# Spectral convolution with KAN layers: modes split over the partition halves, mixing on 64x32 parts of the TensorE array

### Which function is being tuned?

```python
def spectral_conv2d(x, w1, w2):
    b, c, h, w = x.shape                       # 16, 64, 128, 128; MODES = 16
    x_ft = jnp.fft.rfft2(x)
    out_ft = jnp.zeros((b, c, h, w // 2 + 1), dtype=jnp.complex64)
    out_ft = out_ft.at[:, :, :MODES, :MODES].set(jnp.einsum('bixy,ioxy->boxy', x_ft[:, :, :MODES, :MODES], w1))
    out_ft = out_ft.at[:, :, -MODES:, :MODES].set(jnp.einsum('bixy,ioxy->boxy', x_ft[:, :, -MODES:, :MODES], w2))
    return jnp.fft.irfft2(out_ft, s=(h, w))
x1 = spectral_conv2d(v, w1_r + 1j * w1_i, w2_r + 1j * w2_i)       # v = group_norm(x)
x2 = jnp.einsum('bchw,oc->bohw', v, conv_w) + conv_b[None, :, None, None]
y = kan_linear(kan_linear(x1 + x2 ...))                           # over the channels of each pixel
return x + gelu(y)
```

### What was edited?

The modes are no longer copied: row frequencies 0 to 8 are kept on partitions 0 to 63 and 8 to 16 on partitions 64 to 127, written there by the along-w products, whose two halves use the column halves of the array. Mixing then contracts over 64 channels, real and imaginary part of the weights one after the other into the same PSUM place, on 64x32 parts of the array: the two row halves hold two row frequencies, the four column parts four column frequencies. There are 16 steps of 64 products (128 instructions) instead of 32 steps of 16 (32 instructions). VectorE makes three blocks per step (-imaginary, real, imaginary). ScalarE copies 128 partitions and issues the stores itself, in pieces of 1 KB; the layout of the modes in DRAM and the loads of the inverse stage follow. The mixing weights of the positive frequencies are loaded at the end of the forward block, the others at the start of the joint block of statistics and mixing, into the space of the images.

```diff
@@ -34,10 +34,14 @@
 NU = 2 * MODES + 1
 CH_GRP = 8
 N_GRP = C // CH_GRP
-MIX_ROWS = 8
-MIX_BUFS = 3
-MIX_CHUNKS = 2 * MODES // MIX_ROWS
-S_BANK = 8
+
+
+SH = MODES // 2
+PLACES = SH + 1
+
+MIX_O = 16
+MIX_M = 2 * B
+MIX_Q = MODES // 4
 
...
@@ -65,7 +69,7 @@
     ai = 2 * np.pi * np.outer(kx, h) / H
 
     inv_h = np.stack([np.stack([np.cos(ai), np.sin(ai)], 1), np.stack([-np.sin(ai), np.cos(ai)], 1)], 1)
-    inv_h = inv_h.reshape(4 * MODES, 2, H)
+    inv_h = inv_h.transpose(1, 0, 2, 3).reshape(4 * MODES, 2, H)
 
     weight = np.where(ky == 0, 1.0, 2.0)[:, None] / (H * W)
     inv_w = np.concatenate([weight * c.T, -weight * s.T], 0)
...
@@ -82,7 +86,7 @@
 
 def build(nc, x, w1_r, w1_i, w2_r, w2_i, conv_w, conv_b, k1_base, k1_spline, k1_scaler,
           k2_base, k2_spline, k2_scaler, dft_h, dft_w, inv_h, inv_w, pick, ident, out):
-    modes_dram = nc.dram_tensor("modes_scratch", [2 * MODES, 2 * B, MODES * C], F32, kind="Internal").ap()
+    modes_dram = nc.dram_tensor("modes_scratch", [2 * MODES, 4, 2, B, MIX_Q * C], F32, kind="Internal").ap()
     rows_dram = nc.dram_tensor("rows_scratch", [B, H, 2 * MODES * C], F32, kind="Internal").ap()
 
...
@@ -108,35 +112,32 @@
 
 def first_half(nc, t):
 
+    prepare_weights(nc, t)
     with ExitStack() as ctx:
         def sb(name, shape):
             return ctx.enter_context(nc.sbuf_tensor(name, shape, F32))
 
-        modes = sb("modes", [P, NS, 2, 2 * MODES, B])
+        modes = sb("modes", [P, PLACES, 2, 2 * MODES, B])
         stats = sb("stats", [P, B, G, 6])
-        t = dict(t, modes=modes, stats=stats)
-        prepare_weights(nc, t)
+
+        big = sb("big", [P, 4, C * W])
+        rs_signed = sb("rs_signed", [P, 2, B])
+        mix_loaded = [[ctx.enter_context(nc.semaphore(f"mix_loaded{g}{part}")) for part in range(2)] for g in range(2)]
+        t = dict(t, modes=modes, stats=stats, big=big, rs_signed=rs_signed, mix_loaded=mix_loaded)
         forward(nc, t)
-        with ExitStack() as inner:
-
-
-            t["rs_signed"] = inner.enter_context(nc.sbuf_tensor("rs_signed", [P, 2, B], F32))
-            t["mix_w"] = [inner.enter_context(nc.sbuf_tensor(f"mix_w{i}", [P, C, MIX_ROWS, MODES], F32))
-                          for i in range(MIX_BUFS)]
-
-            t["modes_doubled"] = [inner.enter_context(nc.semaphore(f"modes_doubled{i}")) for i in range(2)]
-            t["mix_loaded"] = [inner.enter_context(nc.semaphore(f"mix_loaded{k}")) for k in range(MIX_CHUNKS)]
-            statistics(nc, t)
-            mix_modes(nc, t)
-
-
-def load_mix_part(nc, t, k, part, o0, n_o):
-
-
-    half, rows = k // (MODES // MIX_ROWS), k % (MODES // MIX_ROWS) * MIX_ROWS
-    src = ((t["w1_r"], t["w1_i"]), (t["w2_r"], t["w2_i"]))[half][part]
-    nc.sync.dma_start(t["mix_w"][k % MIX_BUFS][part * C:(part + 1) * C, bass.ds(o0, n_o)],
-                      src[:, bass.ds(o0, n_o), rows:rows + MIX_ROWS, :]).then_inc(t["mix_loaded"][k], 16)
+        statistics_and_mix(nc, t)
+
+
+def load_mix_weights(sp, t, dst, g, part):
+
+
+
+    src = ((t["w1_r"], t["w1_i"]), (t["w2_r"], t["w2_i"]))[g][part]
+    for o0 in range(0, C, MIX_O):
+        for half in range(2):
+            x0 = SH * (half if g == 0 else 1 - half)
+            sp.dma_start(dst[half * C:(half + 1) * C, o0:o0 + MIX_O, :, :],
+                         src[:, o0:o0 + MIX_O, x0:x0 + SH, :]).then_inc(t["mix_loaded"][g][part], 16)
 
 
 def place(j):
...
@@ -323,7 +324,8 @@
             return ctx.enter_context(nc.semaphore(name))
 
         HALF = CH_GRP // 2
-        img = sb("img", [P, 2, C, W])
+        img = big[:, 0:2, :].rearrange("p i (c w) -> p i c w", w=W)
+        weights = big[:].rearrange("p i (o x k) -> p i o x k", x=SH, k=MODES)
         flat = [sb(f"flat{i}", [P, HALF, W]) for i in range(2)]
         freq = sb("freq", [P, 2, NU, C])
         dft_h_sb = sb("dft_h_sb", [P, C])
@@ -331,7 +333,7 @@
         eye = sb("eye_all", [P, P])
         along_h = [ctx.enter_context(nc.psum_tensor(f"along_h{i}", [P, HALF, W], F32)) for i in range(2)]
         turned = [ctx.enter_context(nc.psum_tensor(f"planes{i}", [P, HALF, P], F32)) for i in range(2)]
-        along_w = [ctx.enter_context(nc.psum_tensor(f"along_w{i}", [C, S_BANK, 2, 2 * MODES], F32)) for i in range(3)]
+        along_w = ctx.enter_context(nc.psum_tensor("along_w", [P, PLACES, 2, 2 * MODES], F32))
         img_loaded = [[sem(f"img_loaded{p}{k}") for k in range(N_GRP)] for p in range(2)]
...
@@ -369,17 +371,18 @@
                         sp.wait_ge(stats_ready, 2 * N_GRP * b2 + (N_GRP * (par - 2) + k + 1))
                         sp.sem_inc(seen_by_sp, 1)
                         load(par, 2 * b2 + par, k)
+            for part in range(2):
+                load_mix_weights(sp, t, weights[:, 2 + part], 0, part)
 
         @block.vector
         def _(dve):
             def keep(b):
 
                 dve.wait_ge(along_w_done, b + 3)
-                for i in range(3):
-                    n = min(S_BANK, NS - S_BANK * i)
+                for s0, s1 in ((0, SH), (SH, PLACES)):
                     ins = nc.vector.tensor_copy(
-                        modes[0:C, S_BANK * i:S_BANK * i + n, :, :, bass.ds(b, 1)].rearrange("p s g m b -> p (s g m) b"),
-                        along_w[i][:, 0:n, :, :].rearrange("p s g (m b) -> p (s g m) b", b=1))
+                        modes[:, s0:s1, :, :, bass.ds(b, 1)].rearrange("p s g m b -> p (s g m) b"),
+                        along_w[:, s0:s1, :, :].rearrange("p s g (m b) -> p (s g m) b", b=1))
                 ins.then_inc(modes_kept, 1)
 
             def image(b, b2, par):
@@ -422,12 +425,16 @@
             def w(b, par):
                 pe.wait_ge(freq_ready, N_GRP * b + (N_GRP + 2))
                 pe.wait_ge(modes_kept, b + 1)
-                for s in range(NS):
-                    dst = along_w[s // S_BANK][:, s % S_BANK, :, :].rearrange("p g m -> p (g m)")
-                    ins = nc.tensor.matmul(dst, freq[:, par, s, :], dft_w_sb[:, 0, :], start=True, stop=(s == 0))
-                    if s > 0:
-                        ins = nc.tensor.matmul(dst, freq[:, par, MODES + s, :], dft_w_sb[:, 1, :],
-                                               start=False, stop=True)
+                for j in range(PLACES):
+                    for part in range(2):
+                        for half in range(2):
+                            s = half * SH + j
+                            if part == 1 and s == 0:
+                                continue
+                            ins = nc.tensor.matmul(
+                                along_w[half * C:(half + 1) * C, j, :, :].rearrange("p g m -> p (g m)"),
+                                freq[:, par, part * MODES + s, :], dft_w_sb[:, part, :], start=(part == 0),
+                                stop=(part == 1 or s == 0), skip_group_check=True, tile_position=(0, half * C))
                 ins.then_inc(along_w_done, 1)
 
             def image(b, b2, par, before=True):
...
-def statistics(nc, t):
-
-
-    modes, stats = t["modes"], t["stats"]
+def statistics_and_mix(nc, t):
...
+        parts = big[:].rearrange("p i (o x k) -> p i o x k", x=SH, k=MODES)
+        mix_w = [[parts[:, 2], parts[:, 3]], [parts[:, 0], parts[:, 1]]]
+
+        NRM, MXD = MODES * 3 * B, 2 * MIX_Q * C
+        spare = stats[:].rearrange("p b g k -> p (b g k)")
+        normed = [spare[:, u * NRM:(u + 1) * NRM].rearrange("p (k r b) -> p k r b", r=3, b=B) for u in range(2)]
+        mixed = [spare[:, 2 * NRM + u * MXD:2 * NRM + (u + 1) * MXD].rearrange("p (h f) -> p h f", h=2)
+                 for u in range(2)]
+        ps = [ctx.enter_context(nc.psum_tensor(f"mix_ps{u}", [P, 2, MM], F32)) for u in range(2)]
+        normed_ready, mix_done, mix_kept = sem("normed_ready"), sem("mix_done"), sem("mix_kept")
+        stored = [sem(f"mix_stored{u}") for u in range(2)]
+        seen_by_act = sem("mix_seen_by_act")
         block = ctx.enter_context(nc.Block())
 
         @block.sync
         def _(sp):
             sp.dma_start(pick_sb[:], t["pick"]).then_inc(pick_loaded, 16)
-            for k, ss in enumerate((slice(0, S_BANK), slice(S_BANK, NS))):
-
-                for part in range(2):
-                    src = modes[0:C, ss, :, part * MODES:(part + 1) * MODES, :]
-                    dst = modes[C:P, ss, :, (1 - part) * MODES:(2 - part) * MODES, :]
-                    sp.dma_start(dst.rearrange("p s g k b -> p (s g) (k b)"),
-                                 src.rearrange("p s g k b -> p (s g) (k b)")).then_inc(t["modes_doubled"][k], 16)
-                for part in range(2):
-                    load_mix_part(nc, t, k, part, 0, C)
+            for part in range(2):
+                load_mix_weights(sp, t, mix_w[1][part], 1, part)
 
         @block.tensor
         def _(pe):
...
+            pe.sem_inc(mix_done, 2)
+            for g in range(2):
+                for part in range(2):
+                    pe.wait_ge(t["mix_loaded"][g][part], 32 * (C // MIX_O))
+                for x in range(SH):
```

(124 more changed lines are left out.)

### What does the profiler show before the change?

The page is one execution under the profiler, slowest core; times in us unless marked ns, Lnnn a source line. Parts: engine busy times, 40 slices in busy tenths (PEclk is TensorE's granted clock), DMA queues, the critical chain, the costliest instruction groups (busy, mean ns, idle before and its releaser), DMA issues.

```text
span 3942.7 us, 102047 instructions
## 1 busy us (share of the span) xinstructions
PE 3777.6 (96%) x37098; PEld 2804.4 (71%) x37098; DVE 3545.2 (90%) x3979; ACT 3421.6 (87%) x3528; POOL 110.8 (3%) x132
## 2 busy tenths in 40 slices
PE   4995988999999999999999999999999999999998
PEld 2553944777777777777777777777777777777775
DVE  5774127999999999999999999999999999999996
ACT  1541227999999999999999999999999999999996
POOL 0000000000000000000000000000000000000000
PEclk9997999999999999999999999999999999999999
DMA  5996862322222332222222222322223222222322
GB/s 148 271 246 117 154 196 74 70 69 69 61 61 69 69 69 65 62 63 69 69 69 64 61 65 69 69 69 63 61 66 69 69 69 60 61 69 69 69 64 49
DMA packets 325155, 333.00 MB, mean 84 GB/s; under 512 B 86656, under 2 KB 255360, under 8 KB 323072
## 3 DMA queue, kind: packets, MB, share of 16 engines
q1 hardware_dynamic: 306688, 265.40, 24.9%
q0 software_dynamic: 18432, 67.12, 10.8%
HBM read 239.90 MB, written 88.08 MB: 83 GB/s over the span
## 4 chain that ended last, share of the span: by engine, by line
PE 83%; DVE 0%; issue 0%; ACT 0%; POOL 0%; POOLq 0%; ACTq 0%; DVEq 0%
PE l_ps L1092 78%; PE y_ps L1079 3%; PE y_ps L1071 2%; DVE cube2l L968 0%; DVE cube3r L968 0%; ACT above L1007 0%; ACT offset L1022 0%; ACT size L1018 0%; ACT S L1011 0%; ACT below L1015 0%; DVE cube1r L968 0%; DVE cube1l L968 0%; DVE cube0l L968 0%; ACT L1011 0%; DVE cube0r L968 0%
## 5 line engine op out<-in xcount | busy, mean ns | idle before, releaser
L1022 ACT ACTIVATE offset<-size 128x1024 f32<-128x1024 f32 x1280 | 1241.2, 1045 | 8.1
L1092 PE MATMUL l_ps<-S,kan_w 64*64 64x512 f32 x2048 | 358.2, 592 | 8.0 <-issue 8.0
L968 DVE SCALAR_TENSOR_TENSOR cube0r<-below,offset 128x1024 f32<-128x1024 f32 x256 | 312.1, 1219 | 58.5 <-ACT offset L1022 57.7
L1092 PE MATMUL l_ps<-below,kan_w 64*64 64x512 f32 x2048 | 359.2, 591 | 0.0
L1092 PE MATMUL l_ps<-cube3r,kan_w 64*64 64x512 f32 x2048 | 357.4, 589 | 0.8 <-DVE cube3r L968 0.8
L1092 PE MATMUL l_ps<-cube0r,kan_w 64*64 64x512 f32 x2048 | 358.0, 590 | 0.0
L1092 PE MATMUL l_ps<-cube0l,kan_w 64*64 64x512 f32 x2048 | 357.5, 589 | 0.0
L1092 PE MATMUL l_ps<-cube1l,kan_w 64*64 64x512 f32 x2048 | 357.5, 589 | 0.0
L1092 PE MATMUL l_ps<-cube1r,kan_w 64*64 64x512 f32 x2048 | 357.5, 589 | 0.0
L1092 PE MATMUL l_ps<-cube3l,kan_w 64*64 64x512 f32 x2048 | 357.4, 589 | 0.1
L1092 PE MATMUL l_ps<-inner_cube,kan_w 64*64 64x512 f32 x2048 | 357.4, 589 | 0.0
(11 more groups left out here) (129 smaller groups left out, 8106.6 us busy)
## 6 DMA issues: line engine op xcount, KB each, us to landing
img<-in_x_dram SPq DMA_DIRECT2D x128, 512.0 KB, 6.8
x_ring<-in_x_dram SPq DMA_DIRECT2D x256, 256.0 KB, 4.0
act_out<-in_x_dram POOLq DMA_DIRECT2D x128, 512.0 KB, 6.8
out_dram<-act_out SPq DMA_DIRECT2D x128, 512.0 KB, 2.6
rows_scratch<-rows SPq DMA_DIRECT2D x16, 1024.0 KB, 6.2
rows_t<-rows_scratch SPq DMA_DIRECT2D x512, 32.0 KB, 5.5
mix_w<-in_spec_w_r_dram SPq DMA_DIRECT2D x2, 2048.0 KB, 24.9
mix_w<-in_spec_w_i_dram SPq DMA_DIRECT2D x2, 2048.0 KB, 33.6
```

The source lines that it names most:

```text
L968: nc.vector.scalar_tensor_tensor(out=cube[q][side][:], in0=distance[layer][:], scalar=EDGE - KNOTS[q], in1=offset[layer][q][:], op0=ALU.mi ...
L1022: nc.scalar.activation(offset[layer][q][:], size[layer][:], ACT.Square, bias=-KNOTS[q]).then_inc(offset_ready[layer], 1)
L1092: ins = nc.tensor.matmul(dst[cols, r * MM:(r + 1) * MM], kan_w[layer][rows_, f, :], src[rows_, n * MM:(n + 1) * MM], start=(f == 0), stop= ...
```

### What were the times without the change?

| | before |
|---|---|
| time, median of 3 runs | 3949.87 us (3949.63 to 3950.17) |
| the profiled execution: time, span | 3944.76 us, 3942.7 us |
| busy share of the span: PE, PEld, DVE, ACT | 96%, 71%, 90%, 87% |
| forward transforms, about 42 to 342 us: PE busy, granted clock, DMA share | 274.21 us, 1.00, 0.86 |
| statistics, 342 to 400 us | 11.03 us, 0.58, 1.09 |
| mixing, 400 to 521 us | 114.13 us, 0.95, 0.67 |
| inverse along the rows, 521 to 620 us | 70.12 us, 0.86, 0.70 |
| last stage, 620 to 3942 us | 3299.23 us, 1.00, 0.28 |

### What was predicted before the run?

The prediction took TensorE to set the end almost throughout, with a stall after the forward transforms. Its terms, -34.5 - 46 - 13 + 4 = -89.5 us, take 3949.9 to about 3860 us, range 3825 to 3910.

### Did it help?

The kernel now needs 2.7% less time.

The kernel takes 3841.84 us (median of 4 runs, 3838.24 to 3846.30) against 3949.75 us before: ratio 0.9732, 95% interval 0.9719 to 0.9746, 107.9 us less.

| stage | before, us | after, us | difference |
|---|---|---|---|
| until the forward block is left | 343.0 | 321.6 | -21.4 |
| statistics, to the first mixing product | 57.2 | 22.5 | -34.7 |
| first mixing product to the inverse stage | 121.2 | 75.3 | -45.9 |
| inverse stage, to the first product of the last stage | 83.5 | 88.7 | +5.2 |
| last stage | 3337.9 | 3336.3 | -1.6 |

A forecast was written before the change was run, and what follows sets the result against it.

The forecast's parts named there:

- The gap between statistics and mixing: Before the first normalised row: the stall from copies queued behind weight loads goes, about 34.5 us less, the surest term.
- Mixing, predicted -46: Mixing products: 2,048 instructions on overlapping array parts at 33 ns each, 68 us, 46 us less.
- the shared strided read (55 ns): Mixing: four parts reading the same partitions share the read's rate, 55 ns each, nothing won, kernel about 3905 us.
- Along-w, predicted -13: Forward along-w products alternating between column halves: gain between nothing (weight loads bind) and half (29 us), taken as 13.
- The inverse stage, predicted +4: Inverse stage: loading spectra in 1 KB pieces, four transfers per pair instead of two, may cost 4 us.
- The way to slower that the prediction feared: Mixing: no overlap on the strided read, 227 us, 110 more; kernel about 4022 us; chance of slower 0.06.

### Why the prediction had the time right, and which of its steps were wrong

The kernel became faster by 107.9 us (3949.75 to 3841.84, ratio 0.9732), where 89.5 were predicted. The main cause is that products on different parts of the TensorE array overlap: the mixing products keep TensorE busy for 33.7 us instead of 114.1, the along-w products for 37.3 instead of 65.0. The second is that the weights are in place when the statistics end. In the profiled executions, 98.2 us apart, mixing is worth 45.9 us, the gap ahead of it 34.7, the forward block 21.4, and the inverse stage gives 5.2 us back. The total came out near the forecast partly by luck: in mixing two wrong steps cancel, and the cost forecast for the inverse stage came, but from another cause.

**The gap between statistics and mixing, predicted -34.5, measured -34.7 us.** The prediction read its size from the trace: statistics done at 364.7 us, first normalised row at 399.3. After, 342.5 and 342.8 us. It put the wait down to copies behind weight loads; what ended it was the end of the block, which was left 0.7 us after SyncE had issued the last weight load, at 398.27 us. With the early weights loaded late again, 24.6 us of the gap came back and 10 did not: the early load is the larger part, the copies and the block boundary the smaller.

**Mixing, predicted -46, measured -45.9 us, but by two wrong steps that cancel.** The prediction put 33 ns on each of 2,048 instructions, as products on 64x64 parts of the last stage had shown, 68 us in all, and gave the shared strided read (55 ns) as its main doubt. Measured are 16 ns, 33.7 us in all: four column parts that read the same partitions with a step of 512 bytes overlap. With the products ordered part by part, so that neighbours lie on the same part, the same 2,048 instructions took 172.1 us and the kernel 3941.5 us (one execution), all but 8 us of the time before. That run's mixing had a granted clock of 0.50 throughout. Even if its time halved at 1.00 (an estimate), 86 us would stand against 33.7; so overlap between parts carries the larger share of this gain, and how much the smaller product adds was not shown. The Trainium skill, page "SBUF — State Buffer", section "Door 1: The DMA port swizzle", says that an access that goes to a new 16-byte line pays a penalty. The trace before agrees for products that follow one another on the same part (111 ns with a 512-byte step, 58 ns with packed columns), though the step was not varied by itself; going round the parts, products with the same step cost 16 ns.

What the prediction did not see is that TensorE then stands still for 40.9 us. Written out, mixing is 4,096 instructions, and they are fetched in packets of about 16 KB, one for each step of 256. A step runs in 1.9 us, but its packet came every 3.6 us, and every 6 to 9 us while weights were being loaded. With the products in a loop at fixed addresses, so that a turn's instructions are there already, a step takes 1.9 us from the second turn on where nothing else holds it, 12 packets fewer are fetched, and the kernel takes 3817.1 us, 24.7 us less than after the change. The old mixing did not show this: its products ran in loops, and 256 instructions (four steps of 3.55 us) lasted 14 us. The Trainium skill, page "Runtime: NRT & Kernel Launch", section "Instruction fetch mechanics", says that instructions are refilled in 16 KiB blocks of 256 and that crossing a block is mostly hidden. The trace agrees on the block and not on the cost here: 1.2 to 7 us at each.

**Along-w, predicted -13, measured -21.4 us.** The prediction took less than half of the range from nothing (weight loads bind) to half the time, 29 us. The weight loads do not bind: 70 instructions take 2.3 us instead of 66 in 3.85, and the forward block's last copy ends 29.8 us earlier (312.9 against 342.7). With the products ordered by column half, TensorE is busy with them for 65.8 us again instead of 37.3, and the kernel takes 20.3 us more. Of the 29.8 us, 8.7 are lost at once, which the prediction missed as well: the block is not left before SyncE has issued the early weight loads, at 321 us. With these loads issued after the block, it ended at 312.85 us.

**The inverse stage, predicted +4, measured +5.2 us in the profiled execution, but not for the reason given.** The prediction charged the loads in 1 KB pieces. The eight first of them do take 5.15 us to issue, the four of before 2.50, but the stage's first product does not start later for it (6.1 us after the stage's first transfer is issued, 6.3 before). With the mixing products ordered part by part and the same loads, the whole stage lasts 83.2 us, as before the change (83.5): the loads cost nothing that shows. What grew in the profiled execution is TensorE's time for the same 128 products, 58.8 to 63.5 us (58.5 in the run part by part), with a granted clock of 0.80 in the first 50 us of the stage, against 0.91 before and 0.92 in that run. Why the clock was lower there was not tried.

The way to slower that the prediction feared was no overlap at all, 227 us of mixing (its terms then add up to about 4019 us; it wrote 4022). That would need neighbours on the same part; even then mixing took 172 us, at a clock of 0.50.

### What carries over to other kernels?

When a matmul occupies part of the array, put neighbours in program order on different parts: here the order alone was worth 20 us in the along-w products and 100 us in mixing (one execution), strided operand included. Once products are that cheap, count the instructions too: straight-line code that runs 256 instructions in 1.9 us outran its own fetching, and the same number of products in a loop at fixed addresses made the kernel 24.7 us faster. A prefetch at the end of a block is not free where the block waits for the issuing queue: here the early loads held the forward block for 8.7 us, so look at what the last engine to leave a block was doing. And before a cost that came out as forecast is put down to its forecast cause, look at a run that has the same change without the cost.

### What did the runs show of the hardware that was not expected?

- Matmuls of 64 rows by 32 columns with 64 moving columns went at 15 ns each with their weight loads (256 in 3.85 us), when neighbours lay on eight different parts; on the same part in runs of 16 they took 84 ns, at a granted clock of 0.50.
- Going round the parts, their pace did not follow the granted clock: 16 ns of busy time each at 0.50 (1,142 in 18.73 us) and at 1.00 (926 in 14.99 us). In the run part by part the clock stayed at 0.50 while TensorE was busy for 172 of 175 us.
- Products whose moving columns lie 512 bytes apart cost 111 ns on the same part, products with packed columns 58 (the step was not varied by itself); the former kept their pace at either clock (21 in 2 us at 0.50, 30 in 3 us at 1.00).
- The next 16 KB of TensorE's instructions came about 3.6 us after the last while the transfer engines carried only stores (20.6% busy), and 6 to 9 us after it while weight loads filled them.
